# A gated expert layer with an fp8 FFN: VectorE's finish of a group of tiles moves from two groups behind its rounding to three

## The chip, the core and the metric

One core of a Trainium2 chip runs the kernel. The metric is the device time of one execution in microseconds (us), the median of three runs.

## What is computed

2048 tokens of 512 values pass two gated residual layers. The tail of the kernel is the second one, the FFN, with operands rounded to fp8 e4m3 (cut to what matters):

```python
x = x + tanh(g_xattn[0]) * experts(layernorm(x), ids, ctx)      # 4 experts, one per token
h2 = layernorm(x)
w_scale = max(|weight|) / 448 ; w_q = e4m3(weight / w_scale)
x_scale = max(|h2|) / 448     ; x_q = e4m3(h2 / x_scale)        # one maximum over all tokens
x = x + tanh(g_ffn[0]) * bf16((x_q @ w_q.T) * (x_scale * w_scale))
```

## The kernel before

The tokens are sorted by expert into 16 tiles of 128, and the two layers follow each other, since the fp8 scale needs the maximum over all tokens first. In the tail the tiles go in ten groups: 0, 1, 2-3, 4-5, 6-7, 8-9, 10-11, 12-13, 14, 15. For a group, ScalarE takes the scaled absolute value (L704), VectorE forms the fp8 grid (L1052), adds it to the scaled value (L1058) and rounds the first tile of the group by a subtraction (L1065); TensorE transposes the tiles (L561, L564, L569; a second tile's subtraction is done there), ScalarE copies the result (L710), TensorE multiplies by the weight (L584), ScalarE evicts the product as bf16 (L717), VectorE finishes with the gated addition to x (L1069), and GpSimd stores each tile to its tokens' rows by an indirect DMA (L366). Each engine runs its own instructions in program order. TensorE transposes group g+1 before it multiplies group g; ScalarE evicts a group one group behind its copies and takes absolute values four groups ahead. The evicted products lie in a ring of eight tiles, the transposed tiles and both PSUM areas in rings of four.

Of the kernel before, what the change touches and what calls it, by code (L numbers as in the profile page):

```python
# [43 lines left out]
def gated_experts_kernel(nc, x, ids, ctx_t, g_x, g_f, wf_t, out):  # L44
# [10 lines left out]
    with ExitStack() as stack:  # L55
# [678 lines left out]
        def _(dve):  # L734
# [312 lines left out]
            def grid(g):  # L1047

                dve.wait_ge(v_done, g + 1)
                if reused(g, NB):  # L1050
                    dve.wait_ge(qT_done, reused(g, NB))
                dve.tensor_scalar(ring(vm, g, NB), ring(v, g, NB), 1.5 * 2.0 ** -6, 2.0 ** 20, ALU.max, ALU.mult)\  # L1052
                    .then_inc(vm_done, 1)
# [7 lines left out]
            def rounded(g):  # L1061

                dve.wait_ge(vt_done, g + 1)
                i = split(g)[0][0]
                dve.tensor_tensor(q8[:, i % NB, :], vt[:, i % NB, :], vm[:, i % NB, :], ALU.subtract).then_inc(q8_done, 1)  # L1065

            def finish(g):
                dve.wait_ge(y8_done, g + 1)
                dve.scalar_tensor_tensor(out=rows_of(x1, g), in0=ring(y8, g, NB), scalar=tg[:, 1:2],  # L1069
                                         in1=rows_of(x1, g), op0=ALU.mult, op1=ALU.add).then_inc(out_done, 1)  # L1070

            OUT_BEHIND = 2
            grid(0)
            for g in range(GROUPS + OUT_BEHIND):
                if g + 1 < GROUPS:
                    grid(g + 1)
                if g < GROUPS:
                    shifted(g)
                    rounded(g)
                if g >= OUT_BEHIND:  # L1080
                    finish(g - OUT_BEHIND)

# [25 lines left out]
```

## Time and profile before

| | before |
|---|---|
| median of three runs | 200.79 us (200.54 to 200.84) |
| the profiled execution's own time | 200.62 us |
| its span | 198.9 us |
| busy PE, DVE, ACT, POOL | 150.5, 153.5, 112.6, 82.6 us |
| L1069 DVE finish, ten of them | 10.7 us busy, 4.7 us waited for ACT's eviction (L717) |
| L366 POOL stores, sixteen | 19.6 us busy, 21.6 us waited for DVE's finish (L1069) |
| L584 PE products, sixty-four matmuls | 16.2 us busy |

PE is TensorE, DVE VectorE, ACT ScalarE, POOL GpSimd. The span is the profiled part of one execution. Busy times hold the whole kernel unless a line is named; the tail with its ten groups begins near 155 us and all of those three lines lie in it.

### The profile page before, as it was taken

How to read it: one execution, taken by the hardware profiler on the slowest of the kernel's cores; microseconds unless marked ns; L12 is line 12 of the kernel's file. 1: busy time of each engine (PE TensorE's matmuls, PEld its weight loads, DVE VectorE, ACT ScalarE, POOL GpSimd, SP SyncE). 2: the span in 40 equal slices, each digit the busy share in tenths (PEclk: the TensorE clock that was granted, in tenths of full speed). 3: DMA queues.
4: the chain of work that ended last, by engine and by line, in shares of the span. 5: the costliest groups of instructions: out<-in, count | busy, mean ns of one | idle time of the engine just before them, and what ended most of it. 6: DMA issues, size and time to landing. Idle time of an engine off the chain costs nothing.

```text
span 198.9 us, 3160 instructions
## 1 busy us (share of the span) xinstructions
PE 150.5 (76%) x775; PEld 76.2 (38%) x775; DVE 153.5 (77%) x351; ACT 112.6 (57%) x166; POOL 82.6 (42%) x118
## 2 busy tenths in 40 slices
PE   0151949999999798999998999999950297988700
PEld 0110424443555343544443445555420165654200
DVE  2876797798758799899989788766687876997820
ACT  2366596887524854588878543333322959666610
POOL 8258788321312344322486674011111014566770
PEclk9999996999999999999999999999998559999995
DMA  0937997200000222112212210000000001223351
GB/s 6 365 110 196 393 406 246 78 2 0 0 3 0 54 56 53 26 26 56 54 26 53 52 30 0 3 0 2 0 5 0 0 0 53 105 110 158 158 207 59
DMA packets 15440, 15.68 MB, mean 79 GB/s; under 512 B 10816, under 2 KB 11328, under 8 KB 15424
## 3 DMA queue, kind: packets, MB, share of 16 engines
q1 hardware_dynamic: 12576, 7.09, 11.8%
q0 software_dynamic: 2560, 8.39, 11.6%
q8 instruction: 8, 0.13, 0.3%
q14 instruction: 8, 0.07, 0.1%
q10 hardware_dynamic: 288, 0.00, 0.1%
HBM read 8.92 MB, written 4.19 MB: 66 GB/s over the span
## 4 chain that ended last, share of the span: by engine, by line
PE 43%; DVE 28%; issue 10%; POOL 7%; ACT 7%; DMA 1%; DVEq 1%; POOLq 0%
PE four_ps L467 10%; PE four_ps L459 9%; PE four_ps L472 9%; PE four_ps L584 4%; POOL x L343 3%; PE four_ps L500 3%; DVE bn L894 2%; DVE zT_lo L880 2%; PE q_ps L564 2%; DVE bn L846 2%; DVE w_hi L1058 2%; ACT y L717 2%; DVE z L875 2%; DVE w_lo L838 2%; POOL out L366 1%
## 5 line engine op out<-in xcount | busy, mean ns | idle before, releaser
L366 POOL DMA_INDIRECT out<-x,token_of x16 | 19.6, 1225 | 24.3 <-DVE x L1069 21.6
L361 POOL TENSOR_TENSOR rstd<-var,minus_half 128x1 f32<-128x1 f32 x16 | 8.8, 551 | 49.3 <-DVE var L902 49.3
L648 ACT ACTIVATE zT_hi<-four_ps 128x512 f16<-128x512 f32 x19 | 11.3, 595 | 19.0 <-PE four_ps L500 19.0
L459 PE MATMUL four_ps<-w_hi,hT_hi 128*128 x76 | 21.1, 391 | 0.8 <-ACT w_hi L611 0.7
L639 ACT ACTIVATE sg<-four_ps,job_inv_a 128x512 f32<-128x512 f32 x19 | 12.9, 678 | 15.4 <-PE four_ps L472 12.4
L467 PE MATMUL four_ps<-w_lo,hT_hi 128*128 x76 | 20.3, 392 | 0.0
L343 POOL DMA_INDIRECT x<-in_x,token_of x16 | 17.4, 1087 | 7.0 <-issue 4.2
L459 PE MATMUL four_ps<-w_hi,zT_hi 128*128 x76 | 19.5, 380 | 0.8 <-ACT zT_hi L648 0.8
L630 ACT ACTIVATE w<-x,nmr,rstd 128x512 f32<-128x512 f32 x16 | 13.0, 810 | 11.9 <-DVE nmr L908 11.5
L472 PE MATMUL four_ps<-w_hi,zT_lo 128*128 x76 | 19.5, 379 | 0.0
L467 PE MATMUL four_ps<-w_lo,zT_hi 128*128 x76 | 19.5, 379 | 0.0
L888 DVE SCALAR_TENSOR_TENSOR x<-four_ps,job_mul,x 128x512 f32 x19 | 14.2, 746 | 4.8 <-PE four_ps L472 4.6
L500 PE MATMUL four_ps<-ident,z 128*128 128x128 f32 x76 | 12.0, 280 | 6.4 <-DVE z L875 6.4
L584 PE MATMUL four_ps<-wf_q,qT 128*128 128x512 bf16 x64 | 16.2, 395 | 0.0
L472 PE MATMUL four_ps<-w_hi,hT_lo 128*128 x60 | 15.4, 379 | 0.0
L625 ACT ACTIVATE h<-x,nmr,rstd 128x512 f32<-128x512 f32 x16 | 12.9, 804 | 3.6 <-DVE nmr L862 3.6
L875 DVE SCALAR_TENSOR_TENSOR z<-four_ps,job_z_mul,sg 128x512 f32<-128x512 f32 x16 | 12.0, 749 | 3.4 <-ACT sg L639 3.4
L1069 DVE SCALAR_TENSOR_TENSOR x<-y,tg,x 128x1024 f32<-128x1024 bf16 (+1 forms) x10 | 10.7, 1071 | 4.8 <-ACT y L717 4.7
L353 POOL TENSOR_TENSOR rstd<-var,minus_half 128x1 f32<-128x1 f32 x16 | 8.9, 556 | 13.0 <-DVE var L854 12.9
L880 DVE TENSOR_TENSOR zT_lo<-four_ps,zT_hi 128x512 f16<-128x512 f32 x19 | 13.1, 690 | 0.7
L500 PEld LDWEIGHTS four_ps<-ident,z 128*128 128x128 f32 x76 | 8.7, 140 | 12.4 <-DVE z L875 10.7
L838 DVE SCALAR_TENSOR_TENSOR w_lo<-w,w_bits,w_hi 128x512 f16<-128x512 f32 x16 | 11.6, 749 | 1.8 <-ACT w_hi L611 1.7
(147 smaller groups left out, 306.0 us busy)
## 6 DMA issues: line engine op xcount, KB each, us to landing
w<-in_ctx_t SPq DMA_DIRECT2D x4, 1024.0 KB, 9.4
wf<-in_wf_t SPq DMA_DIRECT2D x1, 512.0 KB, 14.8
x<-in_x,token_of POOLq DMA_INDIRECT x16, 5.5
out<-x,token_of POOLq DMA_INDIRECT x16, 3.1
hT_hi<-h_row SPq DMA_TRANSPOSE x9, 2.3
hT_lo<-h_row SPq DMA_TRANSPOSE x9, 2.3
ids_s<-in_ids SPq DMA_DIRECT2D x1, 8.0 KB, 2.9
g_s<-in_g_x ACTq DMA_DIRECT2D x1, 0.5 KB, 2.7
```

Source lines behind the costliest of these rows:

```text
L343: pool.indirect_dma_start(block_of(x1, i), None, x, bass.IndirectOffsetOnAxis(ap=token_of[:, i:i + 1], axis=0), bounds_check=T - 1).then_i ...
L366: pool.indirect_dma_start(out, bass.IndirectOffsetOnAxis(ap=token_of[:, i:i + 1], axis=0), block_of(x1, i), None, bounds_check=T - 1).then ...
L459: pe.matmul(ps, lhs_hi(k), w_block(w_hi, expert, k), start=(k == 0), stop=False)
L467: mm = pe.matmul(ps, lhs_hi(k), w_block(w_lo, expert, k), start=False, stop=(first is not None and k == K - 1))
L472: mm = pe.matmul(ps, lhs_lo(k), w_block(w_hi, expert, k), start=False, stop=(k == K - 1))
L500: mm = pe.transpose(zT_ps[:, k * P:(k + 1) * P], z[:, k * P:(k + 1) * P], ident[:, :])
L584: mm = pe.matmul(four_ps[:, i % 4 * D:(i % 4 + 1) * D], qT[:, i % NF, k * P:(k + 1) * P], wf_q[:, k * D:(k + 1) * D], start=(k == 0), stop ...
L630: act.activation(block_of(h2, i), block_of(x1, i), ACT.Identity, bias=nmr2[:, :], scale=rstd2[:, :])\
L838: dve.scalar_tensor_tensor(out=w_block(w_lo, e, k), in0=w_block(w32, e, k), scalar=w_scale(e, S_W), in1=w_block(w_hi, e, k), op0=ALU.mult, ...
L875: dve.scalar_tensor_tensor(out=z[:, :], in0=a_ps[:, :], scalar=job_z_mul[:, j:j + 1], in1=sg[:, :], op0=ALU.mult, op1=ALU.mult).then_inc(z ...
L880: dve.tensor_tensor(zT_lo[:, :], zT_ps[:, :], zT_hi[:, :], ALU.subtract).then_inc(zT_lo_done, 1)
L888: dve.scalar_tensor_tensor(out=block_of(x1, tile), in0=y_ps[:, :], scalar=job_mul[:, bass.ds(j, 1)], in1=block_of(x1, tile), op0=ALU.mult, ...
```

## The change

One constant is 3 instead of 2. In VectorE's program the finish of group g then stands behind the rounding of group g+3; behind the last rounding come four finishes instead of three. No operation, buffer or wait is added or taken away.

[...]

## Rows read from the trace of the kernel before

**Rows 1.** Timeline of VectorE in the tail: start us, us, instruction [idle before <-releaser].

```profile
169.08 1.28 DVE L1069 SCALAR_TENSOR_TENSOR x<-y,tg,x 128x1024 f32<-128x1024 bf16 x1
...
173.02 1.29 DVE L1069 SCALAR_TENSOR_TENSOR x<-y,tg,x 128x1024 f32<-128x1024 bf16 x1 [0.40 <-ACT y L717]
```

**Rows 2.** Timeline of TensorE in the tail.

```profile
165.51 1.89 PE L584 MATMUL four_ps<-wf_q,qT 128*128 128x512 bf16 x8
...
175.99 0.38 PE L561 MATMUL q_ps<-minus_ident,hT_hi 128*128 128x128 bf16 x4 [0.67 <-DVE w_hi L1058]
...
179.33 0.38 PE L561 MATMUL q_ps<-minus_ident,hT_hi 128*128 128x128 bf16 x4
...
180.72 1.89 PE L584 MATMUL four_ps<-wf_q,qT 128*128 128x512 bf16 x8
```

**Rows 3.** Timeline of GpSimd at the end.

```profile
185.88 1.43 POOL L366 DMA_INDIRECT out<-x,token_of  x1 [1.10 <-DVE x L1069]
...
193.09 0.97 POOL L366 DMA_INDIRECT out<-x,token_of  x1 [0.30 <-issue]
```

More of the change, by code:

```diff
@@ L1070, in finish @@
                                          in1=rows_of(x1, g), op0=ALU.mult, op1=ALU.add).then_inc(out_done, 1)
-            OUT_BEHIND = 2
+            OUT_BEHIND = 3
             grid(0)
```

## The prediction

> In the tail every pair of tiles passes VectorE (grid, shift, round), TensorE (transposes, then the projection of the group before), ScalarE (two evictions and the next absolute values) and VectorE again (finish), and each finish releases two stores on GpSimd. VectorE sets the pace: in the two rows a finish starts 3.94 us after the previous one, of which 0.40 us is a wait for ScalarE's eviction [rows 1]. That wait closes a loop, because the next shift and round, which TensorE waits for, stand behind it: TensorE idles 0.67 us before the transposes of group 6 [rows 2].
>
> The change removes no work. It moves each finish behind one more shift and round, so the eviction has some 3.5 us more, and the page's 4.7 us of waits before finishes should nearly vanish up to the last groups. Then TensorE is the next limit: one transpose plus one projection takes 179.33 - 175.99 = 3.34 us back to back [rows 2]. The projection of group 2 should still end at 165.51 + 1.89 = 167.40; four such steps take 13.36 us, so the projection of group 6 ends at 180.8 instead of 180.72 + 1.89 = 182.6 [rows 2]. VectorE, at 3.54 us a group without waits [rows 1], is one group ahead by then and reaches the same place about when the eviction does. So the finish of group 6 comes about 1.8 us earlier, a little more if VectorE meets it well.
>
> Behind that finish stand six stores in one unbroken row, from 185.88 to 194.06, 8.2 us [rows 3]; GpSimd, not VectorE's last finish, sets the end. They move as a block, so I expect 1.8 to 2.2 us less, perhaps lessened where earlier stores now crowd together.
>
> The strongest way to a slower end: VectorE gains only the 1.2 us of the postponed finish before its last rounding, so the finish of group 6 stands about 1.4 us later than today and the six stores behind it with it: 202.2 us.
>
> I predict 198.8 us, range 197.8 to 200.3; faster by over 0.2% 0.86, within 0.2% 0.06, slower 0.08.

## The result and the profile after

The edit itself is one line:

```diff
-            OUT_BEHIND = 2
+            OUT_BEHIND = 3
```

The changed kernel takes 198.42 us (median of four runs, 197.8 to 199.12), against 200.81 us for the kernel before (median of four, 200.54 to 201.94): a ratio of 0.9885 with a 95% interval of 0.9861 to 0.9909, or 2.4 us less. The forecast was 198.8 us.

The page of the kernel after: the span, the busy times, and the shares of the chain that ended last by engine.

```profile
span 196.7 us, 3155 instructions
...
PE 148.7 (76%) x770; PEld 76.5 (39%) x775; DVE 152.8 (78%) x351; ACT 112.2 (57%) x166; POOL 83.1 (42%) x118
...
PE 35%; DVE 31%; issue 14%; POOL 12%; ACT 4%; DMA 1%; DVEq 1%; POOLq 0%
```

Busy times have hardly moved. GpSimd's share of the chain has: 12%, from 7% before.

The waits of the tail after (engine, line, what it waited for: us in total, times, longest).

```profile
POOL out L366 <- DVE x L1069: 17.7, 3, 14.6
...
DVE x L1069 <- ACT y L717: 0.9, 2, 0.5
```

VectorE's waits before its finishes fell from 4.7 us to 0.9. GpSimd now waits for a finish three times instead of seven (21.6 us before); the longest, 14.6 us, is the wait ahead of the first store.

VectorE's timeline. First three rows of the kernel before that were not shown: the finish of group 1 with the longest of the waits, the shift of group 7, and the finish of group 6.

```profile
166.13 0.75 DVE L1069 SCALAR_TENSOR_TENSOR x<-y,tg,x 128x512 f32<-128x512 bf16 x1 [1.49 <-ACT y L717]
...
177.91 1.28 DVE L1058 SCALAR_TENSOR_TENSOR w_hi<-w,x_inv,hT_hi 128x1024 f32<-128x1024 f32 x1
...
183.80 1.28 DVE L1069 SCALAR_TENSOR_TENSOR x<-y,tg,x 128x1024 f32<-128x1024 bf16 x1 [0.47 <-ACT y L717]
```

Then the kernel after: the finish of group 1, the two that answer to [rows 1] (groups 2 and 3), and the first three of the four behind the last rounding (group 6, then 7 and 8 in one row).

```profile
166.00 0.74 DVE L1069 SCALAR_TENSOR_TENSOR x<-y,tg,x 128x512 f32<-128x512 bf16 x1
...
168.93 1.28 DVE L1069 SCALAR_TENSOR_TENSOR x<-y,tg,x 128x1024 f32<-128x1024 bf16 x1
...
172.39 1.28 DVE L1069 SCALAR_TENSOR_TENSOR x<-y,tg,x 128x1024 f32<-128x1024 bf16 x1
...
181.10 1.28 DVE L1069 SCALAR_TENSOR_TENSOR x<-y,tg,x 128x1024 f32<-128x1024 bf16 x1
182.87 1.95 DVE L1069 SCALAR_TENSOR_TENSOR x<-y,tg,x 128x1024 f32<-128x1024 bf16 x2 [0.49 <-ACT y L717]
```

From the finish of group 2 to that of group 3 now 3.46 us pass, with no wait, instead of 3.94 [rows 1]. The finish of group 6 ends at 181.10 + 1.28 = 182.38; before, it ended at 183.80 + 1.28 = 185.08. The finish of group 2 begins only 0.15 us earlier than before (168.93 against 169.08): the waits of 0.94 and 1.49 us before the finishes of groups 0 and 1 are gone, but one more grid, shift and rounding now stands ahead of it, which takes 2.27 us (from 166.66, where the grid behind the finish of group 1 begins, to 168.93).

TensorE's timeline. First a row of the kernel before that was not shown: the products of group 5, behind which come the transposes of group 7 at 179.33 [rows 2].

```profile
177.38 1.89 PE L584 MATMUL four_ps<-wf_q,qT 128*128 128x512 bf16 x8
```

Then the kernel after: the first row of each set of transposes of groups 4 to 8 (that of group 6 is left out here), and the products of groups 2 and 6, which answer to [rows 2].

```profile
165.37 1.89 PE L584 MATMUL four_ps<-wf_q,qT 128*128 128x512 bf16 x8
167.09 0.39 PE L561 MATMUL q_ps<-minus_ident,hT_hi 128*128 128x128 bf16 x4
...
170.21 0.39 PE L561 MATMUL q_ps<-minus_ident,hT_hi 128*128 128x128 bf16 x4
...
176.45 0.39 PE L561 MATMUL q_ps<-minus_ident,hT_hi 128*128 128x128 bf16 x4
...
177.84 1.89 PE L584 MATMUL four_ps<-wf_q,qT 128*128 128x512 bf16 x8
179.57 0.39 PE L569 MATMUL q_ps<-ident_bf,hT_hi 128*128 128x128 bf16 x4
```

No row shows an idle time. The transposes of groups 4 to 8 begin at 167.09, 170.21, 173.33, 176.45 and 179.57, exactly 3.12 us apart. The products of group 6 end at 177.84 + 1.89 = 179.73, where they ended at 182.61 before [rows 2]. ScalarE evicts them in time for the finish at 181.10:

```profile
179.77 1.11 ACT L717 ACTIVATE y<-four_ps,out_scale 128x1024 bf16<-128x1024 f32 x1 [0.70 <-DVE x L1069]
```

GpSimd's timeline. First three rows of the kernel before that were not shown: the first stores of groups 2, 3 and 5 (tiles 2, 4 and 8).

```profile
171.17 1.58 POOL L366 DMA_INDIRECT out<-x,token_of  x1 [1.90 <-DVE x L1069]
...
175.11 1.58 POOL L366 DMA_INDIRECT out<-x,token_of  x1 [1.09 <-DVE x L1069]
...
182.54 0.97 POOL L366 DMA_INDIRECT out<-x,token_of  x1 [1.23 <-DVE x L1069]
```

Then the kernel after: the stores of tiles 2, 4, 10 and 15.

```profile
171.02 1.58 POOL L366 DMA_INDIRECT out<-x,token_of  x1 [1.88 <-DVE x L1069]
...
174.82 1.09 POOL L366 DMA_INDIRECT out<-x,token_of  x1 [0.30 <-issue]
...
183.61 1.39 POOL L366 DMA_INDIRECT out<-x,token_of  x1 [0.31 <-issue]
...
190.91 0.97 POOL L366 DMA_INDIRECT out<-x,token_of  x1 [0.30 <-issue]
```

Before, GpSimd stood waiting for a finish ahead of group 3 (1.09 us), group 5 (1.23 us) and group 6 (1.10 us, [rows 3]). After, from tile 2 to tile 15 no store waits more than 0.31 us; some 0.30 us lie between any two stores in these traces. Fourteen stores go in one row from 171.02 to 190.91 + 0.97 = 191.88; before they took from 171.17 to 194.06. The end moved by 2.18 us, and this sum gives it: the row starts 0.15 us earlier, 2.52 us of idle time between its stores are gone (6.44 to 3.92 us), and the stores themselves take 0.47 us more (16.41 to 16.88 us).

The chain that ended last says the same (start us, us, instruction). Before, it passes in turn through an eviction, the shift that stands behind the waiting finish, and TensorE's transposes:

```profile
171.88 1.12 ACT y L717
...
174.65 1.21 DVE w_hi L1058
...
176.37 0.95 PE q_ps L564 x8
```

After, it leaves VectorE at the finish of group 2 and runs through GpSimd's stores to the end:

```profile
169.00 1.23 DVE x L1069
...
171.02 1.58 POOL out L366
```

### The profile page after: what moved, and what is told of

Read it like the earlier page. It is cut to its first block, busy times and chain, and to the rows that moved or that the text cites. A ratio compares the mean times of both kernels' runs of the same rounds, so it can differ in the third digit from the quotient of the medians.

```text
span 196.7 us, 3155 instructions
## 1 busy us (share of the span) xinstructions
PE 148.7 (76%) x770; PEld 76.5 (39%) x775; DVE 152.8 (78%) x351; ACT 112.2 (57%) x166; POOL 83.1 (42%) x118
## 4 chain that ended last, share of the span: by engine, by line
PE 35%; DVE 31%; issue 14%; POOL 12%; ACT 4%; DMA 1%; DVEq 1%; POOLq 0%
PE four_ps L459 10%; PE four_ps L467 10%; PE four_ps L472 9%; POOL out L366 6%; DVE w_hi L1058 3%; POOL x L343 3%; PE four_ps L500 3%; DVE bn L894 2%; DVE zT_lo L880 2%; DVE bn L846 2%; DVE hT_hi L1065 2%; DVE z L875 2%; DVE w_lo L838 2%; DMA ids_s<-in_ids 1%; POOL rstd L353 1%
## 5 line engine op out<-in xcount | busy, mean ns | idle before, releaser
L366 POOL DMA_INDIRECT out<-x,token_of x16 | 20.1, 1256 | 21.7 <-DVE x L1069 17.7
L467 PE MATMUL four_ps<-w_lo,hT_hi 128*128 x76 | 19.8, 383 | 0.0
L584 PE MATMUL four_ps<-wf_q,qT 128*128 128x512 bf16 x60 | 15.4, 392 | 1.2 <-ACT qT L710 0.8
L611 ACT ACTIVATE w_hi<-w,w_bits 128x512 f16<-128x512 f32 x16 | 10.2, 710 | 4.3 <-DVE w_bits L791 4.3
```

Of the source, the lines that this page charges most:

```text
L366: pool.indirect_dma_start(out, bass.IndirectOffsetOnAxis(ap=token_of[:, i:i + 1], axis=0), block_of(x1, i), None, bounds_check=T - 1).then ...
L467: mm = pe.matmul(ps, lhs_hi(k), w_block(w_lo, expert, k), start=False, stop=(first is not None and k == K - 1))
L584: mm = pe.matmul(four_ps[:, i % 4 * D:(i % 4 + 1) * D], qT[:, i % NF, k * P:(k + 1) * P], wf_q[:, k * D:(k + 1) * D], start=(k == 0), stop ...
```

## The experiments

The theory after the two traces: each early finish held VectorE until ScalarE's eviction, so the next shift, the next transposes and in the end the next finish came late, and GpSimd ran dry three times; with the finish a group later nothing waits, and GpSimd's row of stores is the new limit. The main rival: only the end matters, where one finish fewer now stands ahead of the last rounding, which frees TensorE earlier. A second rival: not the wait costs, but that a finish stands ahead of a rounding at all. In the session of these runs the kernel before was measured nineteen more times, with a median of 200.60 us (200.35 to 202.01); the ratios below are to those runs.

### Only the finish of group 6 postponed

Against the kernel before (cut to what matters); `9: [6, 7, 8, 9]` means that these four finishes stand behind the rounding of group 9.

```diff
-            OUT_BEHIND = 2
...
+            FINISH_AFTER = {2: [0], 3: [1], 4: [2], 5: [3], 6: [4], 7: [5], 9: [6, 7, 8, 9]}
...
+                for n in FINISH_AFTER.get(g, []):
+                    finish(n)
```

> Finishes of groups 0 to 5 stay two groups behind; only the finish of group 6 moves behind the last rounding. If the gain comes from the early finishes no longer waiting for ScalarE, all of it is gone, and the finish of group 6 now stands behind one more shift and rounding (0.74 and 0.69 us, about 1.4 us together), ending near 186.0 us of the span instead of 185.1: about 201.6 us, 0.8 us over the kernel before. If it comes from one finish fewer ahead of the last rounding, the time is about 199.6 us, 1.2 us under it.

Measured: 201.11 us, ratio to the kernel before 1.0011 (0.9991 to 1.0031). The rival's 199.6 us lies outside. VectorE's timeline, the finishes of groups 1 and 6:

```profile
166.32 0.75 DVE L1069 SCALAR_TENSOR_TENSOR x<-y,tg,x 128x512 f32<-128x512 bf16 x1 [1.61 <-ACT y L717]
...
184.86 1.28 DVE L1069 SCALAR_TENSOR_TENSOR x<-y,tg,x 128x1024 f32<-128x1024 bf16 x1
```

GpSimd's timeline, the stores of tiles 10 and 15 in the same kernel:

```profile
186.94 0.97 POOL L366 DMA_INDIRECT out<-x,token_of  x1 [1.87 <-DVE x L1069]
...
193.76 0.97 POOL L366 DMA_INDIRECT out<-x,token_of  x1 [0.31 <-issue]
```

The wait of 1.61 us is still there. The finish of group 6 ends at 186.14, near the 186.0 that was expected, and GpSimd waits 1.87 us for it. In the profiled span the last store ends 0.67 us later than before (194.73 against 194.06). The 0.8 us that was expected on the whole time is not shown: the interval of the ratio includes no change.

### Only the finishes of groups 0 to 5 postponed

Against the changed kernel, with the same loop as in the run above.

```diff
-            OUT_BEHIND = 3
...
+            FINISH_AFTER = {3: [0], 4: [1], 5: [2], 6: [3], 7: [4], 8: [5, 6], 9: [7, 8, 9]}
```

> Finishes of groups 0 to 5 stand three groups behind; that of group 6 goes back in front of the last shift and rounding. If the waits of the early finishes are the cause, and GpSimd's unbroken row of stores now sets the end, the last rounding comes some 2 us later than in the changed kernel but the time stays at 198.4 us, within 0.4 us. If the finish that moved behind the last rounding is the cause, the time goes back to about 200.8 us.

Measured: 198.48 us, ratio 0.9881 (0.9837 to 0.9925), the same as the full change. VectorE's timeline, the finish of group 6 with its wait, and the last rounding:

```profile
181.00 1.35 DVE L1069 SCALAR_TENSOR_TENSOR x<-y,tg,x 128x1024 f32<-128x1024 bf16 x1 [1.15 <-ACT y L717]
...
183.04 0.69 DVE L1065 TENSOR_TENSOR hT_hi<-w_hi,hT_hi 128x512 bf16<-128x512 f32 x1
```

GpSimd's timeline in it, the stores of tiles 2 and 15:

```profile
171.10 1.58 POOL L366 DMA_INDIRECT out<-x,token_of  x1 [1.90 <-DVE x L1069]
...
191.64 0.97 POOL L366 DMA_INDIRECT out<-x,token_of  x1 [0.30 <-issue]
```

The last rounding ends at 183.73. In the changed kernel it ended near 181.2, as the finish behind it begins at 181.10. So 2.5 us of VectorE's tail can be given away without moving the time, because GpSimd's row still begins at 171.10 and still runs unbroken. The profiled execution was the slowest of the four (199.18 us): its row ends at 192.61, 0.73 us later than in the changed kernel, as the stores of tiles 9 and 10 took longer (1.48 and 1.62 us, against 0.97 and 1.39).

### The order of before, without the wait

The finishes of groups 0 to 6 add rows of the rounded weight, not the product, so this kernel leaves the FFN's product out of tiles 0 to 11. One wait for the rounded weight is added ahead of the first grid; the first shift of the tail begins at 155.31 us, against 155.23 before, so it costs next to nothing.

```diff
-                dve.wait_ge(y8_done, g + 1)
-                dve.scalar_tensor_tensor(out=rows_of(x1, g), in0=ring(y8, g, NB), scalar=tg[:, 1:2],
+                if g < 7:
+                    n = len(tiles_of(g))
+                    product = wf_q[:, 0:n * D].rearrange("p (b d) -> p b d", d=D)
+                else:
+                    dve.wait_ge(y8_done, g + 1)
+                    product = ring(y8, g, NB)
+                dve.scalar_tensor_tensor(out=rows_of(x1, g), in0=product, scalar=tg[:, 1:2],
...
             OUT_BEHIND = 2
+            dve.wait_ge(wfq_done, K)
```

> The order of the kernel before (two groups behind), but the finishes of groups 0 to 6 add rows of the rounded weight, which is there since the tail began, in place of the product, so that they wait for no eviction; same size and type of operands. If the wait is the cost, the finishes before group 7 come with no wait, each a group earlier than in the changed kernel, the stores begin their row some 2.3 us earlier, and the time is 196 to 197 us. If the cost is that a finish stands in front of the next rounding, whatever it waits for, the time stays at 200.8 us.

Measured: 197.26 us, ratio 0.9824 (0.9777 to 0.9871); a quarter of a microsecond above the range that was expected, and far from 200.8. VectorE's timeline, the finishes of groups 2 and 6, and of 7 with 8 in one row:

```profile
166.50 1.28 DVE L1074 SCALAR_TENSOR_TENSOR x<-wf_q,tg,x 128x1024 f32<-128x1024 bf16 x1
...
179.51 1.28 DVE L1074 SCALAR_TENSOR_TENSOR x<-wf_q,tg,x 128x1024 f32<-128x1024 bf16 x1
...
183.68 1.95 DVE L1074 SCALAR_TENSOR_TENSOR x<-y,tg,x 128x1024 f32<-128x1024 bf16 x2 [1.49 <-ACT y L717]
```

GpSimd's, the stores of tiles 2, 12 and 15:

```profile
168.58 1.58 POOL L366 DMA_INDIRECT out<-x,token_of  x1 [1.85 <-DVE x L1074]
...
185.76 0.97 POOL L366 DMA_INDIRECT out<-x,token_of  x1 [1.45 <-DVE x L1074]
...
189.59 0.97 POOL L366 DMA_INDIRECT out<-x,token_of  x1 [0.30 <-issue]
```

No early finish waits, in the very order of the kernel before. The row of stores begins 2.4 us earlier than in the changed kernel (168.58 against 171.02). Part of that is lost again at the store of tile 12, where GpSimd waits 1.45 us for the finish of group 7, which in turn waits 1.49 us for its eviction.

### Four groups behind

```diff
-            OUT_BEHIND = 3
+            OUT_BEHIND = 4
```

> All finishes four groups behind. If GpSimd's row of stores from the finish of group 2 on sets the end of the changed kernel, no wait is left to remove and the row starts about 2.2 us later: 200.2 us, between 199.4 and 200.9, slower than three groups behind though VectorE waits no more than there. If VectorE's or TensorE's pace still sets the end, the time is 198.4 us or less.

Measured: 200.04 us, ratio 0.9969 (0.9943 to 0.9996), some 1.6 us slower than three groups behind. GpSimd's timeline, the stores of tiles 2, 5, 6 and 15:

```profile
173.20 1.45 POOL L366 DMA_INDIRECT out<-x,token_of  x1 [1.86 <-DVE x L1069]
...
178.46 0.98 POOL L366 DMA_INDIRECT out<-x,token_of  x1 [0.30 <-issue]
179.74 1.02 POOL L366 DMA_INDIRECT out<-x,token_of  x1 [0.30 <-issue]
...
191.80 0.97 POOL L366 DMA_INDIRECT out<-x,token_of  x1 [0.30 <-issue]
```

The row starts at 173.20, 2.18 us later than three groups behind, and is unbroken too. In this profiled run (199.34 us, one of the faster of ten) it is 1.29 us shorter (19.57 against 20.86 us), as more stores take only 0.97 or 0.98 us, so that its end is 0.89 us later than with three groups behind; the median of the ten runs lies 1.6 us higher. Either way the end moves later with the start of the row, and not with VectorE, whose last rounding comes earlier than in the changed kernel (it ends by 179.9, where the finishes behind it begin).

## Why the prediction was right, and where it was off

The forecast was 198.8 us, between 197.8 and 200.3; the measured 198.42 us lies inside.

**The cause.** The change is worth 2.4 us (200.81 to 198.42 us) because VectorE, ahead of a group's finish (the gated addition to x), no longer stands still until ScalarE has evicted the group's product. Those waits were 4.7 us in the tail and are 0.9 us now. So the finishes of the middle groups come earlier, and GpSimd, which stores the finished tiles, no longer runs dry: 2.52 us of idle time between its last fourteen stores are gone. The proof that it is the wait is a kernel with the old order, two groups behind, whose finishes of groups 0 to 6 read data that was already there: it took 197.26 us. The order there is that of before and those waits are gone; the product is left out of tiles 0 to 11, and rows of the rounded weight, of the same size and type, stand in its place.

**"The wait closes a loop": right.** The forecast said that each wait delays the next round. The shift and rounding of the next group stood behind the waiting finish; TensorE waited for them before its transposes (0.67 us before those of group 6), and what it produced late became the next late eviction; the chain that ended last shows this order in the kernel before (an eviction at 171.88, a shift at 174.65, transposes at 176.37, the next eviction on the chain at 182.65 us). After the change TensorE has no idle time from the products of group 2 to those of group 7, and the finish of group 6 ends 2.7 us earlier (182.38 against 185.08 us).

**The change pays in the middle, not at the end: right.** The forecast saw the waits go "up to the last groups". With only the finish of group 6 moved behind the last rounding the kernel took 201.11 us, no gain. With all but that one moved it took 198.48 us, the whole gain.

**"TensorE is the next limit", at 3.34 us a group: the step was mis-sized, and TensorE did not set the end.** The forecast let four such steps bring the products of group 6, and with them its finish, 1.8 us earlier. TensorE's step is 3.12 us: five sets of transposes follow each other at that distance. The 3.34 us were read between two rows without an idle time, and taken for a step without waits. A group of products lasted 1.89 us by its rows, but the next transposes can follow 1.73 us after its start (177.84 to 179.57), and in the kernel before they started 1.95 us after it (177.38 to 179.33): some 0.2 us of waiting for VectorE's shift of group 7, which ended at 179.19 us, lay in it and was covered by the modelled end of the products' row. The Trainium skill, in "Perfetto Trace Analysis", section "Tensor Engine Instruction (MATMUL, LD_WEIGHTS)", says that the end of a TensorE instruction is an estimate of the profiler; this trace agrees, as the group's 1.89 us overlap the next row's start by 0.16 us. Four steps of 0.22 us less make 0.9 us; with a start 0.14 us earlier, that is why the products of group 6 moved by 2.9 us (182.61 to 179.73) and not by 1.8. Nor did VectorE have to wait for them: ScalarE had evicted them by 180.88 us, and VectorE, at work without a wait, came to the finish at 181.10. That the two would meet about there was forecast, and is so. TensorE's pace reaches the end in the kernel whose early finishes wait for nothing (197.26 us): there GpSimd waits 1.45 us for a finish that waits 1.49 us for the eviction of products from an unbroken row of TensorE's work.

**"The last six stores move as a block with the finish of group 6": the direction right, the gate wrong.** That GpSimd's stores, and not VectorE's last finish, set the end was right. The forecast added the whole gain of the finish of group 6 to that end. This finish moved 2.7 us, the end of the profiled span only 2.2. GpSimd no longer waits for it: it is still busy with earlier stores when the finish ends at 182.38 us, and comes to the first of the six at 183.61. The gate is now the finish of group 2, from which on fourteen stores run without a break (171.02 to 191.88 us). Two runs bear this out. When the last rounding was put back by 2.5 us, the time stayed at 198.48 us. When every finish was put one more group back, so that the row began at 173.20 us, the time rose to 200.04 us, although VectorE waited for evictions no longer than with three groups behind (0.5 against 0.9 us). The forecast's closing phrase, that earlier stores might crowd together, names this; the sum did not hold it. The two errors have opposite signs: the finish of group 6 moved 0.9 us more than the sum said, and the end 0.5 us less than that finish. That the forecast came within 0.4 us is in part luck.

**The fear of a slower end: not met, but real for a part of the change.** The forecast's way to 202.2 us was that VectorE gains only the finish postponed from its last rounding, so that the finish of group 6 comes later. That is what the kernel with only this finish moved does: its finish of group 6 ended 1.06 us later (186.14 against 185.08). Its time, 201.11 us, shows no gain, but no loss clear of the noise either. In the full change that finish ends earlier, at 182.38 us, because the waits ahead of it are gone.

TensorE's clock has hardly a part in it. From 164 us of the span the granted clock is 1.00, the 2.4 GHz level, in both kernels up to the last products. It rises from the 1.2 GHz level between 162 and 164 us (a mean of 0.71 before, 0.84 after), and the products of group 2 begin at 165.51 and 165.37 us, so at most 0.14 us of the gain can come from it.

## What to carry to other kernels

When an engine both feeds a pipeline and finishes its results, count how late the result is ready against how late the engine asks for it: a wait ahead of the next feeding step comes back one round later as another wait, and moving the finish one round back removes it at no cost of work. Move it no further than that, since the results leave later: here the third group gained 2.4 us and the fourth gave 1.6 us of it back. And sum up the last engine in line on its own, from the first piece it can take to the last; once its waits are gone, its own row is the time.

## What the runs showed of the hardware

A store that GpSimd issues takes 0.97 or 0.98 us of GpSimd when VectorE is idle (the last three of every kernel here), and from there up to 1.93 us while VectorE works (the longest in the kernel with only the finish of group 6 moved); in the changed kernel the ten from tile 2 to tile 11 take 13.0 us together, 1.30 us each. At 1.49 us a store with its gap this is what makes a row of fourteen 20.9 us long. The Trainium skill, in "SBUF — State Buffer", section "SBUF: two separate sides", says that GpSimd cannot write the descriptors of its DMAs while VectorE runs an operation in a mode that takes both ports. The traces agree in that many stores are slower beside VectorE's work, but not beside all of it: with the finishes four groups behind, stores of 0.98 and 1.02 us ran while VectorE shifted, rounded and finished (178.46 to 180.76 us). Which of VectorE's instructions slows a store was not isolated.
